# Two key heads share the contraction rows of a score product, and maxima are issued beside scores

## The edit

Heads j = 0 and 1 take contraction rows 0 to 63, heads j = 2 and 3 take rows 64 to 127; the third piece of 16 rows of a head, which held low times low, now holds the row of the maximum and the ones. `T16` lays two heads side by side, so one transpose turns 128 columns, the transposed queries and keys take half the columns, and their copies out of PSUM are 128 partitions wide. Each score or maximum product names the 64 rows it uses (`tile_position`). In `attend` the two products of a max slot are put right behind the score products. Products with a tile of zeros go to the other 64 rows beside the products of the first maxima, and in steps with no max slot ("alone"). A memset of the queries' rows 64 to 127 on VectorE and one of the keys' on GpSimd are gone; a smaller one of the pads on GpSimd is new. The low part of the queries is computed once, not twice.

```diff
-        QTf = cut(H0 * SO, F16)
+        QTf = cut(PAIRS * SO, F16)
-        KT = cut(KV0 * S, F16).rearrange("p (h s) -> p h s", h=KV0)
+        KT = cut(KV0 // 2 * S, F16).rearrange("p (i s) -> p i s", i=KV0 // 2)
...
+        def half_rows(j):
+            return slice(TW * (j // 2), TW * (j // 2) + TW)
+        def max_row(j):
+            return slice(TW * (j // 2) + TMAX, TW * (j // 2) + TMAX + 1)
+        def head_pairs(j, first=0, n=G0):
+            return slice(G0 * (j % 2) + first, G0 * (j % 2) + first + n)
...
+            def keys(j, first, n):
+                return KT[half_rows(j), j % 2, first:first + n]
...
             def half(m, second, b):
-                MM(bank(b), queries(m), KT[:, MT[m][1], second * BANK:(second + 1) * BANK], start=True, stop=True).then_inc(half_ready, 1)
+                j = MT[m][1]
+                MM(bank(b), queries(m), keys(j, second * BANK, BANK), start=True, stop=True, tile_position=(TW * (j // 2), 0)
+                   ).then_inc(half_ready, 1)
...
+            fills = []
+            def fill_other_half(j, n, b, first=0):
+                at = TW * (1 - j // 2)
+                if fills and fills[-1] != at:
+                    e.wait_ge(fill_done, len(fills))
+                fills.append(at)
+                MM(psum[:, b, first:first + n], warm[at:at + TW, 0:P], warm[at:at + TW, 0:n], start=(b != 7), stop=True,
+                   tile_position=(at, 0), skip_group_check=True).then_inc(fill_done, 1)
...
-                    for h in range(h0, h1):
-                        last = pe.transpose(bank16(o)[0:TW, (h - h0) * P:(h - h0) * P + rows],
-                                            T16[0:rows, u % QR, h, :], id16[0:rows, 0:rows])
+                    for i in range(i0, i1):
+                        last = pe.transpose(bank16(o)[:, (i - i0) * P:(i - i0) * P + rows],
+                                            T16[0:rows, u % QR, 2 * i:2 * i + 2, :].rearrange("p e c -> p (e c)"), id16[0:rows, 0:rows])
...
                 half(i, 0, half_bank(i))
+                fill_other_half(MT[i][1], BANK, 1)
...
+            def key_maxima(n, part):
+                kind, which, b = slots[n]
+                j = MT[which][1]
+                return MM(bank(b + part), queries(which), keys(j, part * BANK, BANK), start=True, stop=True, tile_position=(TW * (j // 2), 0))
...
-            def attend(step):
+            def attend(step, n=None):
+                beside = n is not None and slots[n][0] == "max"
                 if step < 0:
...
                 else:
+                    alone = not beside and step + 1 < NST and step > 2 and step % NK not in (1, 2)
+                    j = GJ[min(step + 1, NST - 1) // NK][1]
+                    spare = (GN, 2 * GN) if step + 1 < SB else (GN, BANK - GN)
                     if step + 1 < NST:
                         scores0(step + 1, 0)
+                    if alone:
+                        fill_other_half(j, spare[1], 7, spare[0])
+                    if beside:
+                        slot_ready(n)
+                        last = key_maxima(n, 0)
+                    if step + 1 < SB:
+                        scores0(step + 1, 1)
+                        if alone:
+                            fill_other_half(j, spare[1], 7, spare[0])
+                    if beside:
+                        key_maxima(n, 1).then_inc(max_ready, 1)
                     if step >= 2 and step % 2 == 0:
                         products(step - 2)
                         products(step - 1)
-                    if step + 1 < SB:
-                        scores0(step + 1, 1)
+                if n is not None and not (beside and step >= 0):
+                    slot(n)
...
             for n in range(5, 11):
-                attend(n)
-                slot(n + 7)
+                attend(n, n + 7)
...
-                dve.tensor_copy(KT[0:TW, :, u * P:(u + 1) * P],
-                                bank16(6)[0:TW, 0:4 * P].rearrange("p (h s) -> p h s", h=4)).then_inc(kT_moved, 1)
+                dve.tensor_copy(KT[:, :, u * P:(u + 1) * P],
+                                bank16(6)[:, 0:KV0 // 2 * P].rearrange("p (i s) -> p i s", i=KV0 // 2)).then_inc(kT_moved, 1)
...
-            dve.memset(QTf[TW:P, :].bitcast(U32), 0).then_inc(q_zeroed, 1)
```

More of the change, by code:

```diff
@@ L49 @@
 GQC = [G0 * (b - a) for a, b in GROUPS]
-MT = [(g, j, i) for g in range(NG) for j in range(KV0) for i in range(GQC[g] // P)]
+KV_ORDER = (0, 1, 2, 3)
+PAIRS = H0 // 2
+MT = [(g, j, i) for g in range(NG) for j in KV_ORDER for i in range(GQC[g] // P)]
 NH = GQC[0] // P
-GJ = [(g, j) for g in range(NG) for j in range(KV0)]
+GJ = [(g, j) for g in range(NG) for j in KV_ORDER]
 NST = len(GJ) * NK
@@ L56 @@
 TW = 4 * D0
+TMAX = 2 * D0
 F0 = 704
@@ L171, in build @@
         cut = area1()
-        QTf = cut(H0 * SO, F16)
-        QT = [QTf[:, H0 * a:H0 * b].rearrange("p (h s) -> p h s", h=H0) for a, b in GROUPS]
-        KT = cut(KV0 * S, F16).rearrange("p (h s) -> p h s", h=KV0)
+        QTf = cut(PAIRS * SO, F16)
+        QT = [QTf[:, PAIRS * a:PAIRS * b].rearrange("p (i s) -> p i s", i=PAIRS) for a, b in GROUPS]
+        KT = cut(KV0 // 2 * S, F16).rearrange("p (i s) -> p i s", i=KV0 // 2)
         V0 = cut(NK * KV0 * QD).rearrange("p (t g d) -> p t g d", t=NK, g=KV0)
@@ L241, in build @@
         warm_zeroed = sem("warm_zeroed")
-        q_zeroed = sem("q_zeroed")
-        k_filled = sem("k_filled")
+        pad_filled = sem("pad_filled")
         prep = sem("prep")
@@ L267, in build @@
         half_ready = sem("half_ready")
+        fill_done = sem("fill_done")
         half_done = sem("half_done")
@@ L423, in exp_count, with paired, by_half @@
             return 2 * step + part if step < SB else 2 * SB + step - SB
+        def half_rows(j):
[4 more added lines that the diff above has]
+            return slice(G0 * (j % 2) + first, G0 * (j % 2) + first + n)
+        def paired(area, u, h0, h1):
+            return area[:, u % QR, h0:h1, :].rearrange("p (i e) (r d) -> p e i r d", e=2, r=4)
+        def by_half(area, u, h0, h1):
+            return area[:, u % QR, h0:h1, :].rearrange("p (e i) d -> p e i d", e=2)
         def score_bank(step, part=0):
@@ L590, in queries @@
                 g, j, i = MT[m]
-                return QT[g][:, G0 * j:G0 * j + G0, :].rearrange("p h s -> p (h s)")[:, i * P:(i + 1) * P]
+                return QT[g][half_rows(j), head_pairs(j), :].rearrange("p h s -> p (h s)")[:, i * P:(i + 1) * P]
+            def keys(j, first, n):
+                return KT[half_rows(j), j % 2, first:first + n]
             def half(m, second, b):
-                MM(bank(b), queries(m), KT[:, MT[m][1], second * BANK:(second + 1) * BANK], start=True, stop=True).then_inc(half_ready, 1)
+                j = MT[m][1]
+                MM(bank(b), queries(m), keys(j, second * BANK, BANK), start=True, stop=True, tile_position=(TW * (j // 2), 0)
+                   ).then_inc(half_ready, 1)
             e.wait_ge(warm_zeroed, 1)
@@ L628, in turn_qk @@
                 e.wait_ge(lo_done, u + 1)
-                groups = ((4, 0, 8, qa_ready, qa_moved), (5, 8, 16, qb_ready, qb_moved), (6, 16, 20, kT_ready, kT_moved))
-                for o, h0, h1, ready, moved in groups[0 if u < QTILES else 2:]:
+                groups = ((4, 0, 4, qa_ready, qa_moved), (5, 4, 8, qb_ready, qb_moved), (6, 8, 10, kT_ready, kT_moved))
+                for o, i0, i1, ready, moved in groups[0 if u < QTILES else 2:]:
                     rows = min(P, SO - u * P) if o < 6 else P
@@ L640, in first_half @@
                 if i == 0:
-                    e.wait_ge(q_zeroed, 1)
-                    e.wait_ge(k_filled, 1)
                     e.wait_ge(qa_moved, QTILES)
@@ L648, in first_half, with slot_ready @@
                 half(i, 0, half_bank(i))
-            def slot(n):
+                fill_other_half(MT[i][1], BANK, 1)
+            def slot_ready(n):
                 kind, which, b = slots[n]
@@ L664, in slot @@
                     e.wait_ge(v0_out, NK)
+                if kind == "max" and which == NH:
+                    e.wait_ge(fill_done, 2 * NH)
+            def key_maxima(n, part):
+                kind, which, b = slots[n]
+                j = MT[which][1]
+                return MM(bank(b + part), queries(which), keys(j, part * BANK, BANK), start=True, stop=True, tile_position=(TW * (j // 2), 0))
+            def slot(n):
+                slot_ready(n)
+                kind, which, b = slots[n]
                 if kind == "half":
                     half(which, 1, b)
+                    fill_other_half(MT[which][1], BANK, b + 1)
                 elif kind == "max":
[L668 to L671, removed]
+                    key_maxima(n, 0)
+                    key_maxima(n, 1).then_inc(max_ready, 1)
                 elif kind == "row":
@@ L677, in slot @@
                         e.wait_ge(max_done, max_tiles(which)[-1] + 1 - NH)
-                    dst = psum[TW:TW + 1, b, :].bitcast(F16)
```

(78 more changed lines are left out.)

## The computation

```python
x = x + L0_attn(layernorm(x))        # the change is in here
x = x + L0_ffn(layernorm(x))         # ternary weights, 256 -> 704 -> 256
x = x + L1_attn(layernorm(x))        # 32 heads of 64, window of 33 keys
x = x + L1_ffn(layernorm(x))

def L0_attn(h):                      # H = 16, KV = 4, D = 16, S = 1024 keys
    q, k, v = rope(h @ Wq), rope(h @ Wk), h @ Wv
    k, v = repeat(k, 4), repeat(v, 4)
    scores = einsum('bshd,bthd->bhst', q, k) / 4
    return einsum('bhst,bthd->bshd', softmax(scores), v) @ Wo
```

## Baseline

| what | value |
|---|---|
| median of 3 runs | 203.65 us (203.48 to 204.79) |
| the profiled execution's own time | 204.5 us |
| its span on the slowest core | 202.7 us |
| PE, DVE, ACT, POOL busy, share of the span | 88%, 81%, 50%, 53% |
| the first attention's steps for the first query group | about 38 to 76 us |

### One profiled run, no edit

One profiled execution on the slowest core, in us unless ns is written; L12 is line 12 of the kernel. 1 busy time (PEld: TensorE's weight loads), 2 busy tenths in 40 slices (PEclk: granted clock), 3 DMA queues, 4 the chain that ended last, 5 costly groups with the idle time before them and its releaser, 6 DMA issues.

```text
span 202.7 us, 4487 instructions; the slowest of 8 cores (200.9 to 202.7 us)
## 1 busy us (share of the span) xinstructions
PE 178.0 (88%) x1672; PEld 105.8 (52%) x1672; DVE 164.5 (81%) x352; ACT 102.2 (50%) x236; POOL 107.7 (53%) x105
## 2 busy tenths in 40 slices
PE   7398787999999999759999699599899987999794
PEld 2155752444454544325556355266554766888571
DVE  6567979978796964995787999987999999894675
ACT  2035799779988772615764633232423241525540
POOL 5253620089999999550452638750647665533110
PEclk9958999999999999976999999969999999999999
DMA  4649999997000000000000000220000120000001
GB/s 108 202 122 252 299 289 325 333 276 222 3 0 3 2 0 3 0 0 3 0 3 0 2 3 0 45 51 13 13 3 0 34 49 13 3 0 3 0 0 52
DMA packets 13684, 13.83 MB, mean 68 GB/s; under 512 B 5632, under 2 KB 12000, under 8 KB 13408
## 3 DMA queue, kind: packets, MB, share of 16 engines
q1 hardware_dynamic: 12960, 13.03, 23.1%
q10 hardware_dynamic: 704, 0.52, 1.2%
HBM read 12.24 MB, written 0.26 MB: 62 GB/s over the span
## 4 chain that ended last, share of the span: by engine, by line
PE 37%; DVE 30%; issue 8%; ACT 5%; POOL 4%; ACTq 0%; DVEq 0%; POOLq 0%
PE psum L723 7%; PE psum L710 6%; PE psum L670 5%; PE psum L755 4%; DVE xn L359 3%; PE psum L904 3%; ACT area L1212 3%; PE psum L788 2%; DVE mneg L1415 2%; DVE area L1543 2%; DVE area L1565 2%; DVE area L1563 2%; DVE mneg L1486 2%; PE psum L729 2%; DVE area L1538 2%
## 5 line engine op out<-in xcount | busy, mean ns | idle before, releaser
L1212 ACT ACTIVATE area<-psum 128x320 f32<-128x320 f32 (+1 forms) x96 | 42.2, 496 | 18.2 <-PE psum L710 16.6
L1486 DVE TENSOR_REDUCE mneg<-psum 128x1 f16<-128x1024 f32 x31 | 37.1, 1221 | 10.4 <-PE psum L670 10.4
L710 PE MATMUL psum<-area 128*128 128x320 f16 (+1 forms) x96 | 28.7, 338 | 1.1 <-ACT area L1212 0.7
L723 PE MATMUL psum<-area 128*32 128x160 f32 (+1 forms) x512 | 23.2, 301 | 0.3 <-DVE thr L1428 0.3
L670 PE MATMUL psum<-area 128*128 128x512 f16 x62 | 19.0, 388 | 2.5 <-DVE mneg L1486 2.3
L1822 POOL TENSOR_TENSOR area<-area 128x512 f32<-128x512 f32 (+1 forms) x11 | 14.3, 1300 | 9.1 <-DVE area L1543 9.1
L723 PEld LDWEIGHTS psum<-area 128*32 128x32 f32 x512 | 13.1, 112 | 10.0 <-issue 6.5
L710 PEld LDWEIGHTS psum<-area 128*128 128x128 f16 x96 | 9.1, 98 | 16.9 <-ACT area L1212 9.3
L1805 POOL TENSOR_SCALAR t<-area,thr 128x1408 f16<-128x1408 f32 (+2 forms) x4 | 12.1, 3032 | 9.6 <-DVE thr L1428 9.5
L348 POOL TENSOR_SCALAR rstd<-mv 128x1 f32<-128x1 f32 (+2 forms) x12 | 2.8, 234 | 26.5 <-DVE mv L341 26.5
L904 PE MATMUL psum<-wo_s,area 128*128 128x256 f32 x64 | 15.1, 381 | 0.2 <-ACT area L1257 0.2
(11 more groups left out here) (142 smaller groups left out, 418.0 us busy)
## 6 DMA issues: line engine op xcount, KB each, us to landing
area<-f1w SPq DMA_DIRECT2D x2, 1024.0 KB, 15.0
wq_s<-wq SPq DMA_DIRECT2D x1, 2048.0 KB, 12.8
wo_s<-wo SPq DMA_DIRECT2D x1, 2048.0 KB, 18.9
area<-w SPq DMA_DIRECT2D x2, 704.0 KB, 8.0
area<-x_in SPq DMA_DIRECT2D x4, 256.0 KB, 7.4
area<-vals SPq DMA_DIRECT2D x32, 32.0 KB, 1.9
area<-w SPq DMA_DIRECT2D x1, 640.0 KB, 10.7
wk_s<-wk SPq DMA_DIRECT2D x1, 512.0 KB, 8.4
```

What stands on the lines that cost most here:

```text
L710: MM(bank(score_bank(step, part))[:, 0:heads * group_size(step)], KT[:, j, kt * P:(kt + 1) * P], q, start=True, stop=True).then_inc(st_rea ...
L723: last = MM(psum[QD * h:QD * h + QD, 7, 0:n], V0[:, kt, GJ[r][1], :], prob0[:, step % PR, h * n:(h + 1) * n], start=(kt == 0), stop=(kt == ...
L1212: act.activation(prob0[:, step % PR, part * n:(part + 1) * n], bank(score_bank(step, part))[:, 0:n], ACT.Exp, scale=float(D0) ** -0.5).the ...
L1486: dve.tensor_reduce(mneg[:, which:which + 1], psum[:, b:b + 2, :], AX.XY, ALU.max, negate=True).then_inc(max_done, 1)
```

## Forecast, written ahead of the run

TensorE was taken to bound the kernel from 41 to 76 us, where the change acts most. Savings of 2.3 + 0.9 + 0.2 less 0.4 us gave 3.0 us, so 200.6 us, range 198.0 to 204.0.

## On the chip

The edit cost 1.5% of the run time.

The changed kernel is slower: the ratio to the kernel before is 1.0154, 95% interval 1.0096 to 1.0213. Its undisturbed executions took 206.82 and 207.95 us, those of the kernel before 203.48 to 204.79 us. (Two further executions, 217.69 and 218.64 us, in which some cores were held at a lower clock through the whole run, as also happens to the kernel before, are left out of the ratio.)

What follows compares the result with a forecast made beforehand.

Steps and rivals of the forecast that it cites:

- I expect the same of two halves of the rows: At 41 to 76 us: products on different row halves of the array run side by side, as the 16 value products do.
- Fifteen maxima beside scores of the other half: At 41 to 76 us: 15 paired max slots each hide 0.27 us, at most 4.0 us off TensorE, 2.3 us counted.
- The stage ahead of it, 0.9 us: Before 41 us, VectorE pacing first maxima: smaller turned-key copies (0.7 us), fewer transposes and shorter query copies save 0.9 us.
- The last maxima of the second group give perhaps 0.2 us: Second query group: its last maxima were to save perhaps 0.2 us.
- New waits and zero products take back 0.4 us: Cost term of the sum: added waits and zero products were to lose 0.4 us.
- The case for the other side: Half-filled rows drop the clock to 1.2 GHz for some 10 of 35 us: about 205.6 us; slower, chance 0.12.

## Looking back

### Why the prediction was wrong

The prediction was 3.0 us less, 200.6 us; the kernel became 1.5% slower, 206.8 to 208.0 us. The main cause of the measured outcome is TensorE's granted clock, whose loss the prediction's sum put at nothing. The changed kernel's score and maxima products use 64 of the array's 128 rows, and it is at 1.2 GHz in stretches where the kernel before kept 2.4 GHz. With nothing changed but the rows of these products, from 128 to 65, the kernel before took 235 us instead of 204 and one of its cores was at 1.2 GHz from 50 to 80 us with TensorE busy all the time. In the changed kernel zero products on the other half of the array hold most of this off (without them it took 213.3 us or more, mean clock 0.89 to 0.91), but not all: its slowest core, 206.2 us at a mean clock of 0.925, took 4.4 us longer over the same stretches than core 6 of the same execution, 200.4 us at 0.957. Of these 4.4 us, 1.6 lie at about 118 us, where the run with 65 rows loses as much on all its cores: there fewer rows are enough by themselves. Another 1.4 lie at 28 to 32 us. Ahead of that fall the half-row products had zero products beside them, and TensorE had less to do than in the kernel before (busy 2.64 of the 4 us from 25 us on, before 3.20): there the cause is open. The time is that of the slowest of eight cores, and which core is struck changes from one execution to the next.

Point by point, as the prediction had it:

- "I expect the same of two halves of the rows", that they run side by side: right. A maxima product beside a score product adds 0.08 us to the chain, not 0.22.
- Fifteen maxima beside scores of the other half were to take up to 4.0 us from TensorE, 2.3 us of it from the time, because ScalarE and the reductions "soon bind". This is the step of the sum that failed. The count itself is two too high: `attend(step)` issues the scores of step + 1, so 13 slots pair and 7 share a half, at most 3.5 us. The three stretches between the products that sum up the softmax's denominators, one for each key head, of the first query group, all at 2.4 GHz, went from 26.73 to 27.77 us, 1.0 us longer. The prediction counted what the pairing hides and took for free what it needs: both score products and both maxima products ahead of the value products. That order alone, in the kernel before, made the same stretches 28.42 us, 1.7 us longer, since the second score product then waits for ScalarE with nothing in between. In that run ScalarE's waits for scores rose from 2.3 to 3.9 us in 29 us. Against it the layout with the pairing took back 0.65 us. Nor was the pairing worth 2.3 us without the new order: with the old one put back, some of the maxima still ran beside scores, and the three stretches were 26.61 us, 0.12 less than before.
- The stage ahead of it, 0.9 us: the right direction and too small. From the first turning of the queries to the first row of maxima it is 16.76 us before and 14.77 us at the full clock, 2.0 us less. The copies of the turned keys took 282 ns, by an estimate of 279; the rest of the gain, about 1.3 us, was put at 0.2 us; how it is shared between half as many transposes, shorter copies of the queries and the memset that is gone was not measured. On six of the eight cores the clock fell at 28 to 32 us and took 1.4 of the 2.0 us back.
- "The last maxima of the second group give perhaps 0.2 us": they gave nothing. From the sixth to the eighth denominators it is 16.42 us before and 16.53 us at the full clock.
- "New waits and zero products take back 0.4 us": the zero products cost nothing by themselves. Without them the stretches at the full clock were the same to 0.01 us.
- The case for the other side, half-filled rows counting as less work and the clock falling, with 205.6 us: this side came, and was given 12 chances in 100. That the number is near is in part luck: it holds 1.5 us for zero products that don't overlap, which they do, and nothing for the order, 1.0 us; and it had the clock fall in the stage from 41 to 76 us, where the slowest core lost 0.85 us to it. There was a hint to weigh it by: the score and maxima products of the old kernel filled 128 rows, many of them with zeros, and from 20 to 85 us it never fell below 2.4 GHz. What those zero rows were worth to it was never asked.

On the slowest core the terms are, in us: front 0.6 less, up to the first denominators 0.25 less, the three stretches 1.9 more (1.04 order, 0.85 clock), and the rest, to the eighth denominators, 3.7 more, of which 2.2 are the difference to core 6, from the clock at 74 to 77, 87 to 98 and 118 us: 4.7 in all.

With the layout kept and the old order put back the kernel took as long as before (ratio 0.9997, interval 0.9943 to 1.0052): its best core ended at 198.6 us, its slowest at 203.1 us. With the order alone and 128 rows it was slower by 0.7% (ratio 1.0074, interval 1.0043 to 1.0105). Neither alone makes the slowdown of 1.5%, and the clock is what keeps the layout from being a gain. Not shown is what makes one core fall and another not in the same execution, nor why the stretch at 1.2 GHz around 90 us lasts longer on five of the cores.

### What to carry to other kernels

Before a product is cut to fewer rows, ask what clock the full rows were holding: rows of zeros that look like waste took no time here, and leaving them out cost 15%. When instructions of one in-order queue are moved together so that they can run side by side, count what stood between them: a long group of products between two dependent ones was covering another engine's latency. Look at all eight cores and their clocks, not at the mean: a gain that seven cores show is lost if the eighth falls.

### What the runs showed of the hardware that was not expected

- The granted clock depends on how many of the array's rows the products use, not only on whether TensorE is busy: 0.50 of full speed over 30 us with TensorE busy 10.00 of every 10 us, 65 rows a product, against 1.00 with 128 rows. The Trainium skill ("TensorE: Matmul & The Clock Gate", Part 1) describes the clock as set by how busy TensorE has recently been. The runs differ from that in one thing: busy time alone doesn't decide it.
- The same program takes either of two courses on cores of one execution. With 65 rows one core was at 2.4 GHz from 34 to 88 us and ended at 203.9 us, its seven neighbours fell and ended at 228.4 to 233.2 us.
- A product with a tile of zeros on the other 64 rows, started beside a real one, adds no measurable time and does count for the clock: with 49 of them recorded on the slowest core the mean clock of the cores is 0.925 to 0.958, without them 0.887 to 0.910.
